# Causal attention: the order of a sequence's eight units, and where the users of one shared PSUM bank stand among them

### Which function is being tuned?

```python
NH, NKV = (4, 2); HD = C // NH               # 4 heads of 32, each pair shares keys and values
h = _rmsnorm(x, ln1_w)
q, k, v = h @ wq.T, h @ wk.T, h @ wv.T       # split into heads
q = q * cos + _rotate_half(q) * sin
k = k * cos + _rotate_half(k) * sin
scores = jnp.einsum('bhtd,bhsd->bhts', q, k) / jnp.sqrt(jnp.float32(HD))
scores = jnp.where(causal[None, None], scores, jnp.float32(-1e+30))
att = jax.nn.softmax(scores, axis=-1)
y = jnp.einsum('bhts,bhsd->bhtd', att, v).transpose(0, 2, 1, 3).reshape(Bx, Tx, Cx)
x = x + y @ wo.T
```

### Which lines change?

Two units of the widest block and two of the narrowest alternate, and then two of 384 and two of 256 columns. Before, the widths rose through the sequence. The users of `PJ` move with it: the next sequence's input is turned in unit 2 behind the output projection (before: unit 1, ahead of it), the projections follow in units 3 and 4 (before: 1 to 3), the values in unit 5 (before: 4). The scaling of the previous sequence's output moves from unit 1 to unit 0 on DVE, and the three steps that normalise the sequence after the next move back by one unit.

```diff
-    U = 2 * T
+    ORDER = ((3, 0), (0, 0), (3, 1), (0, 1), (2, 0), (1, 0), (2, 1), (1, 1))
+    U = len(ORDER)
...
-                    t, pair = u // 2, u % 2
+                    t, pair = ORDER[u]
...
-                        if u == 1 and nxt is not None:
-                            if prev is None:
-                                pe.wait_ge(v_copied.sem, v_copied.done(b))
-                            else:
-                                pe.wait_ge(rsumsF_ready.sem, rsumsF_ready.done(prev))
-                            turn_h(nxt, 1 - q)
                         if u == 2 and prev is not None:
-                            if nxt is not None:
-                                pe.wait_ge(rotated.sem, rotated.done(nxt, 1))
-                            else:
-                                pe.wait_ge(rsumsF_ready.sem, rsumsF_ready.done(prev))
                             out_project(prev)
                         if u == 3 and nxt is not None:
+                            project(nxt, 1 - q, 0)
+                        if u == 4 and nxt is not None:
                             pe.wait_ge(rotated.sem, rotated.done(nxt, 2))
                             project(nxt, 1 - q, 2)
                         turn(b, q, u)
                         if u == 0 and prev is not None:
                             pe.wait_ge(v_copied.sem, v_copied.done(b))
                             turn_sums(prev)
-                        if u == 1 and nxt is not None:
-                            project(nxt, 1 - q, 0)
                         if u == 2 and nxt is not None:
                             if prev is None:
-                                pe.wait_ge(rotated.sem, rotated.done(nxt, 1))
+                                pe.wait_ge(v_copied.sem, v_copied.done(b))
                             else:
                                 pe.wait_ge(x1_ready.sem, x1_ready.done(prev))
+                            turn_h(nxt, 1 - q)
+                        if u == 3 and nxt is not None:
+                            pe.wait_ge(rotated.sem, rotated.done(nxt, 1))
                             project(nxt, 1 - q, 1)
-                        if u == 3 and nxt is not None:
+                        if u == 4 and nxt is not None:
                             pe.wait_ge(rotated.sem, rotated.done(nxt, 3))
                             project(nxt, 1 - q, 3)
-                        if u == 4 and nxt is not None:
+                        if u == 5 and nxt is not None:
                             values(nxt, 1 - q)
...
-                        if u == 1 and nxt is not None:
+                        if u == 2 and nxt is not None:
                             copy_h(nxt, 1 - q)
-                        if u == 4 and nxt is not None:
+                        if u == 5 and nxt is not None:
                             copy_v(nxt, 1 - q)
...
-                        if u == 1 and prev is not None:
+                        if u == 0 and prev is not None:
                             scale(prev)
-                        if u == 1 and nxt is not None:
-                            rotate(nxt, 1 - q, 0)
                         if u == 2 and prev is not None:
                             tail(prev)
-                        if u == 2 and nxt is not None:
+                        if u == 3 and nxt is not None:
+                            rotate(nxt, 1 - q, 0)
                             rotate(nxt, 1 - q, 1)
-                        if u == 3 and nxt is not None:
+                        if u == 4 and nxt is not None:
                             rotate(nxt, 1 - q, 2)
                             rotate(nxt, 1 - q, 3)
```

More of the change, by code:

```diff
@@ L1986, in turn @@
                         pe.wait_ge(probT_ready.sem, probT_ready.freed(b, 2 * u + i + 1))
-                        for m in range(u // 2 + 1):
+                        for m in range(ORDER[u][0] + 1):
                             ins = pe.transpose(PT[i][:, m * P:(m + 1) * P],
@@ L2101, in copy @@
                 def copy(b, q, u, i):
-                    w = (u // 2 + 1) * P
+                    w = (ORDER[u][0] + 1) * P
                     a.wait_ge(turned.sem, turned.done(b, 2 * u + i + 1))
@@ L2105, in copy @@
                         a.wait_ge(o_ready.sem, o_ready.freed(b, u + 1))
-                    a.activation(probT[u % 2][:, i, 0:u // 2 + 1, :],
+                    a.activation(probT[u % 2][:, i, 0:w // P, :],
                                  PT[i][:, 0:w].rearrange("p (m n) -> p m n", n=P), ACT.Copy)\
@@ L2235, in main @@
                         if nn is not None:
-                            if u == 4:
+                            if u == 5:
                                 norm_stats(nn, q)
-                            if u == 5:
+                            if u == 6:
                                 norm_apply(nn, q)
-                            if u == 6:
+                            if u == 7:
                                 rms_apply(nn, q)
```

### What does the profiler show before the change?

The page is one execution under the profiler, slowest core; times in us unless marked ns, Lnnn a source line. Parts: engine busy times, 40 slices in busy tenths (PEclk is TensorE's granted clock), DMA queues, the critical chain, the costliest instruction groups (busy, mean ns, idle before and its releaser), DMA issues. The chain is left out here.

```text
span 5384.2 us, 90940 instructions
## 1 busy us (share of the span) xinstructions
PE 4986.1 (93%) x31410; PEld 4089.0 (76%) x31410; DVE 2442.8 (45%) x8512; ACT 2009.0 (37%) x5306; POOL 288.9 (5%) x429
## 2 busy tenths in 40 slices
PE   8899988888999899999999986999988889999999
PEld 5688855666777689999999973777745547888888
DVE  3355567776555611222222236444444435555555
ACT  1244444443333322233333333555544453333332
POOL 1000000110000100000000000000021110000000
PEclk9999999998999888999999997999988889999999
DMA  4000000000000000000000000000000000000000
GB/s 135 1 0 0 0 0 0 0 0 1 0 0 0 0 1 2 2 2 1 2 2 2 1 1 0 0 0 0 0 1 0 0 1 3 6 4 4 6 4 7
DMA packets 31720, 25.73 MB, mean 5 GB/s; under 512 B 4250, under 2 KB 28882, under 8 KB 30932
## 3 DMA queue, kind: packets, MB, share of 16 engines
q1 hardware_dynamic: 30052, 20.94, 1.3%
q10 hardware_dynamic: 1392, 1.38, 0.1%
HBM read 18.12 MB, written 4.19 MB: 4 GB/s over the span
## 5 line engine op out<-in xcount | busy, mean ns | idle before, releaser
L706 PEld LDWEIGHTS psum<-r_L_W,m_hF 128*128 128x128 f32 (+1 forms) x6144 | 764.8, 192 | 111.1 <-issue 47.1
L706 PE MATMUL psum<-r_L_W,m_hF 128*128 128x128 f32 (+1 forms) x6144 | 776.0, 276 | 12.3 <-ACT m_hF L767 12.3
L1503 PE MATMUL psum<-r_W_ihT,l_zeros 128*128 128x128 f32 x5152 | 712.6, 287 | 0.0
L1503 PEld LDWEIGHTS psum<-r_W_ihT,l_zeros 128*128 128x128 f32 x5152 | 640.8, 198 | 29.8 <-issue 1.6
L1510 PE MATMUL psum<-l_seq,r_W_hhT 128*128 (+1 forms) x4096 | 519.8, 259 | 10.7 <-issue 10.7
L1510 PEld LDWEIGHTS psum<-l_seq,r_W_hhT 128*128 128x128 f32 x4096 | 514.7, 197 | 12.1 <-issue 11.8
L1552 DVE TENSOR_TENSOR l_prods<-l_sig_if,l_gc 128x32 f32<-128x32 f32 x512 | 98.6, 193 | 813.5 <-ACT l_gc L1533 813.5
L193 PE MATMUL psum<-m_z_high,m_W_high 128*128 128x512 f32 (+1 forms) x1024 | 438.2, 428 | 28.0 <-DVE m_W_low L833 15.1
L762 ACT ACTIVATE m_gate<-psum 128x512 f32<-128x512 f32 (+1 forms) x384 | 229.3, 597 | 619.0 <-PE psum L193 617.5
L864 DVE SCALAR_TENSOR_TENSOR m_acc<-psum,m_c,m_acc 128x128 f32<-128x128 f32 x1344 | 378.5, 345 | 178.8 <-PE psum L706 172.0
L811 DVE TENSOR_TENSOR m_hF<-psum,m_gate 128x512 f32<-128x512 f32 (+1 forms) x384 | 262.5, 689 | 391.7 <-ACT m_gate L762 388.5
(11 more groups left out here) (272 smaller groups left out, 7745.4 us busy)
## 6 DMA issues: line engine op xcount, KB each, us to landing
r_X<-in_x SPq DMA_DIRECT2D x16, 256.0 KB, 4.4
out_x<-r_X SPq DMA_DIRECT2D x16, 256.0 KB, 2.2
r_L_W<-in_L_w1T SPq DMA_DIRECT2D x1, 1364.0 KB
r_L_W<-in_L_w3T SPq DMA_DIRECT2D x1, 1364.0 KB
r_adj_t<-in_adj_t ACTq DMA_DIRECT2D x1, 1024.0 KB, 6.0
r_L_W<-in_L_w2T SPq DMA_DIRECT2D x8, 128.0 KB
r_WihT<-in_WihT SPq DMA_DIRECT2D x1, 1024.0 KB
r_WhhT<-in_WhhT SPq DMA_DIRECT2D x1, 1024.0 KB
```

The costliest lines, as they stand in the source:

```text
L706: ins = pe.matmul(Y[e % 2][:, t * P:(t + 1) * P], hF[e % 2 * C + j][0:size, t * P:(t + 1) * P], w["W2"][0:size, e, j, :], start=(j == 0), ...
L1503: pe.matmul(G[:, par, s // 8, s % 8 // 2 * P:(s % 8 // 2 + 1) * P], zeros[:, :], res["W_ihT"][:, 0:P], start=False, stop=False, skip_group ...
```

### What were the times without the change?

| | before |
|---|---|
| median of 3 runs | 5387.41 us |
| profiled execution: its own time | 5386.0 us |
| profiled execution: span | 5384.2 us |
| PE busy over the span | 4986.1 us (93%) |
| ACT busy over the span | 2009.0 us (37%) |
| DVE busy over the span | 2442.8 us (45%) |
| first and last output projection of the attention | 3958.7 and 4433.7 us |
| PE waiting for the exponentials ahead of scores (4000 to 4440 us) | 39.4 us, 29 times |
| ACT waiting for turned probabilities (same stretch) | 68.4 us, 69 times |
| ACT waiting for maxima (same stretch) | 57.8 us, 24 times |

### What did the forecast say?

The prediction took a ring between PE and ACT to bound the attention stage: 31.3 us a sequence at full clock, 33.0 with most low clock staying, 0.9 us more for each of 16 sequences, 15 us, so 5402 us, range 5350 to 5445.

### What happened to the run time?

The kernel now needs 0.76% more time.

| | before | after |
|---|---|---|
| median of 20 runs each | 5376.53 us | 5419.18 us |
| ratio to before, 95% interval | | 1.0076 [1.0051, 1.0101] |
| profiled execution: span | 5384.2 us | 5413.7 us |
| PE busy | 4986.1 us (93%) | 4984.0 us (92%) |
| first to last output projection of the attention | 475.0 us | 504.2 us |

A forecast was written before the change was run, and what follows sets the result against it.

The forecast's parts named there:

- a ring of waits between PE and ACT: Attention stage: PE's scores wait for ACT's exponentials, ACT's copies for PE's turns; one sequence takes 32.07 us.
- the ring's sum: Attention stage: scores, turns, copies and exponentials added up, claimed not to depend on the order of units.
- The copies of the sums and of h make ACT stand still behind heavier work: Attention, units 0 and 2: ACT's copies wait behind heavy turns on PE; 31.3 us a sequence at full clock.
- units 0 and 2 grow: Attention: unit 0 from 3.1 to about 4.6 us, unit 2 to about 5.5 us.
- The low clock stays: PE in attention: most half-level clock stays, put at about 2.5 us a sequence before; 33.0 us a sequence likeliest.
- 33.8 for as much low clock as before: Attention: 33.8 us a sequence if PE has as much half clock as before the change.
- Its slower rival: Attention: longer gaps in units 0 and 2 keep half clock through four projections; 35.5 us, 5442 us; slower by over 0.5%: 0.38.
- The 0.9 us more for each of 16 sequences: Attention: each of 16 sequences takes 0.9 us more, 15 us in all, about 5402 us.
- The faster end: Attention: alternation keeps PE at full clock, boundary cheaper; 29.5 us a sequence, 5346 us; faster by over 0.5%: 0.24.

### Why was the prediction right about the direction, and what it sized wrong?

The main cause of the loss is ACT's stop at the copy of the next sequence's turned input, h. The change puts PE's turn of h behind the output projection and a heavy turn (eight blocks) in unit 2, the third of a sequence's eight units of work, and ACT, which works in order, waited 5.1 us a sequence there, where it had waited 1.3. With that one copy moved behind the next unit's exponentials, and nothing else, the changed kernel took 5354.55 us and not 5419.18, and was faster than the kernel before (0.9955 [0.9929, 0.9982]). In the profiled executions the attention stage took 475.0 us before, 504.2 after, and 447.1 with the copy moved.

The prediction forecast 5402 us, slightly slower than before, and the kernel took 5419.18 us, slower by 0.76%. The direction was right, and so was the place where ACT would stand still. The size was not: it forecast 15 us more and 42.7 came. The chance of more than 0.5% slower, which came, was put at 0.38, no higher than that of a change within 0.5%. That 5402 lies as close to 5419 as it does is partly luck, as it was added to 5387.41 us, the median of three runs before, and the median of twenty is 5376.53. Point by point:

- *The stage is bound by a ring of waits between PE and ACT, and the ring's sum doesn't depend on the order.* No run speaks against it. With the new order of units alone the kernel took 5370.5 us, no different from before, and a sequence summed from each unit's fastest 29.8 us against 30.0. Before the change no sequence ran at full clock throughout, so a smaller cost of the order at full clock is not ruled out.
- *The copies of the sums and of h make ACT stand still behind heavier work, and units 0 and 2 grow.* This held, also in size: 4.6, 2.5, 5.5, 4.5, 4.2, 4.0, 2.7 and 3.3 us were forecast for the eight units at full clock, 31.3 in sum, and the fastest of each were 4.53, 2.41, 5.67, 4.67, 4.23, 4.07, 2.72 and 3.02, 31.31 in sum. That the heavy turn is what matters in unit 2 was too narrow: with the old order of units, the new places alone for the steps that share one PSUM bank, and so a four-block turn there, ACT still stopped for 5.6 us in one sequence, the attention took 496.7 us, and the kernel 5393.76 us.
- *The low clock stays and costs a little less than the 2.5 us of before, so a sequence takes 33.0 us.* This is the term that was mis-sized. The low clock covered 9.7 us of a sequence after, 8.9 before, but cost 3.7 us and not the 1.7 that lie between 31.3 and 33.0. In ten of the thirteen middle sequences two patterns took turns: it lay mainly on units 2 and 3, with 8.18 us against 5.67 for unit 2, or mainly on units 3 and 4, with 6.7 and 6.3 us against 4.67 and 4.23. An average sequence in the middle of the stage came to 35.0 us; the prediction had named 33.8 for as much low clock as before and then gone below it with no row that said so. Its slower rival, by which the clock stays at half through all four projections at 35.5 us a sequence, came closer to that time, though the projections did not all run at half clock. The Trainium skill's page TensorE: Matmul & The Clock Gate, in its Part 1, gives the two levels of the clock as 1.2 and 2.4 GHz. The traces agree: the granted clock is 0.50 of full speed where an eight-block turn takes 1.91 us, and 1.00 where it takes 1.04.
- *The 0.9 us more for each of 16 sequences make 15 us.* The 0.9 us are counted from 32.07 us, which is one sequence before; the middle sequences before ran from 30.25 to 34.53 us, 32.57 on average. From that average, ring and low clock together made it 2.4 us (at least 1.3 and at most 1.1), and 29.2 us over the stage in the profiled executions. The medians differ by 42.7 us, some 13 more than the two profiled executions do, as the profiled one before lies 9.5 us above its median and the one after 3.7 us below. Single executions of the kernel after range from 5379.65 to 5453.47 us; what part of the 13 us lies in the attention stays open.
- *The faster end, by which alternation keeps PE at full clock.* It did not come with the change as made. With the copy of h moved and the turn of the sums ahead of the heavy turn, the clock was granted in full (1.00 in the middle of the stage, 0.84 after the change), the attention took 422.0 us and the kernel 5310.42 us.

### What carries over to other kernels?

On an engine that works in order, a copy that waits for another engine belongs behind the work that is ready, and its source belongs early in the other engine's list. What ACT waits for is then read as a chain (here scores, output projection, turn, turn of h, copy, exponentials, scores), and a reordering is priced by summing that chain for each unit. The sum starts from an average over sequences, as here one sequence and the next differed by some 4 us before the change. If PE's clock is down in part of the stage, price the sum at both levels, and find out which unit the low stretch will fall on.

### What did the runs show of the hardware that was not expected?

The granted clock responded far more to a small move of waits than the busy times suggest: with one copy moved on ACT it rose from 0.84 to 0.96 in the middle of the stage, and with one more step moved on PE to 1.00, while PE's busy time in those 350 us went only from 290.44 to 298.37 us. Nor does more busy time go with more clock: before the change PE was busy for 303.24 us of the same stretch, at 0.87. The longest wait of PE for exponentials ahead of scores does not tell them apart either: it was 1.9 us after the change and with the copy moved, and 1.2 us with both moves.

Of the 108.8 us between 5419.18 and 5310.42, the attention gives back 82.2 in the profiled executions (504.2 to 422.0). Another 17.8 us there lie ahead of the attention, whose first output projection started at 3959.5 and 3941.7 us, in stages that the edits don't touch. Inside the attention, a middle sequence fell from 35.0 to 29.05 us on average. After the change one of the thirteen middle sequences had full clock throughout and took 31.53 us; with both edits twelve had, and took about 29.0 us each. So some 2.5 us of this came from the ring and some 3.4 from the clock.
